# Per-tile down-products in the tail, and five pieces of the plan one unit later

## The edit

The output product, the third turn, the gate and up products of half 0, and the router product are each put one unit later; the router now shares a unit with a CT turn. In the tail, the down-product of each of the four token tiles goes to a bank of its own, with its own carry on VectorE and its own wait before its scatter. The carries are put between the steps of the slot table. The number of filler products before the slots goes from 24 to 28.

```diff
- (0, 9): [('OUTP', -1)],
+ (1, 0): [('OUTP', -1)],
  (1, 3): [('Y', 2)],
  (1, 5): [('CT', 0)],
- (1, 7): [('T3', -1)],
- (1, 8): [('GATE0', -1)],
- (1, 9): [('UP0', -1)],
- (2, 0): [('ROUTER', -1)],
- (2, 1): [('CT', 0)],
+ (1, 8): [('T3', -1)],
+ (1, 9): [('GATE0', -1)],
+ (2, 0): [('UP0', -1)],
+ (2, 1): [('ROUTER', -1), ('CT', 0)],
...
-WARM_NORM, WARM_SLOT = 16, 24
+WARM_NORM, WARM_SLOT = 16, 28
...
+        DOWNB = [POSTB, AVB, PREB, bank[1]]
...
             def down_scatter(b, par, j):
 
+                if b == B - 1:
+                    pool.wait_ge(s["last_rows"], j + 1)
+                elif j == 0:
+                    pool.wait_ge(s["post_free"], bank_uses("DOWN", b))
                 if j == 0:
-                    pool.wait_ge(s["post_free"], bank_uses("DOWN", b))
...
-            carry(B - 1, 1, tail_use("DOWN"))
+
+            def last_carry(j):
+                dve.wait_ge(s["last_down"], j + 1)
+                v.scalar_tensor_tensor(rows[1][:, j, P:2 * P], DOWNB[j][:, 0:P], 0.5, xres[:, B - 1, j],
+                                       ALU.mult, ALU.add).then_inc(s["last_rows"], 1)
+
+            last_carry(0)
             dve.wait_ge(s["table"], 6)
...
+            last_carry(1)
             dve.wait_ge(s["table"], 7)
...
+            last_carry(2)
             dve.wait_ge(s["table"], 9)
...
+            last_carry(3)
             dve.wait_ge(s["table"], 13)
...
                 elif name == "DOWN":
                     post_bank(n)
                     pe.wait_ge(s["last_hid"], 2)
-                    down_products()
+                    for j in range(TILES):
+                        for c in two:
+                            last = mm(DOWNB[j][:, 0:P], hid[:, c, P * j:P * j + P], down_t[:, c], c == 0, c == 1)
+                        last.then_inc(s["last_down"], 1)
...
             keep_warm(WARM_SLOT)
-            pe.wait_ge(s["post_free"], tail_use("DOWN") + 1)
+            pe.wait_ge(s["last_rows"], TILES)
```

More of the change, by code:

```diff
@@ L395, in build @@
             route score_tanh expert_in tanh_g place_ready numbered
-            rows_sent0 rows_sent1 pads_sent pad_ready table table_ps table_ready last_inner last_sg last_hid
+            rows_sent0 rows_sent1 pads_sent pad_ready table table_ps table_ready last_inner last_sg last_hid last_down last_rows
             slot_in0 slot_in1 slot_in2 slot_in3 slot_in4 slot_in5 slot_in6 slot_in7 d_xt_ps d_xt_ready d_gu_ps d_tanh d_sg d_hid d_ht_ps d_ht_ready d_dn_ps
```

## The computation

```python
x = x + L0_attn(layernorm(x))        # 64 splats
x = x + L0_ffn(layernorm(x))         # ternary weights
x = x + L1_attn(layernorm(x))        # causal, 16 heads, 4 key heads, then Wout and bout
x = x + L1_ffn(layernorm(x))         # below

logits = x @ w_router.T              # 16 experts, the best one for each token
scores = sigmoid(logits) * one_hot(top_1(logits))
gate, up = split((scores * x) @ gate_up_proj[e])
expert_out = (up * silu(gate)) @ down_proj[e]
shared = silu(x @ w_gate.T) * (x @ w_up.T) @ w_down.T
out = shared + expert_out
```

## The kernel as it stood

| what | value |
|---|---|
| median of 3 runs | 666.89 us (666.03 to 667.75) |
| the profiled execution | 665.07 us, span 663.2 us |
| PE busy | 565.3 us (85%) |
| DVE busy | 447.8 us (68%) |
| ACT busy | 345.7 us (52%) |
| POOL busy | 241.3 us (36%) |
| granted TensorE clock, mean | 0.948 |

### Its profile

How to read it: one execution, slowest core, us unless ns; L and a number is a source line. 1 busy time by engine, 2 the same in 40 slices (tenths; PEclk the granted TensorE clock), 3 DMA queues, 4 the chain that set the end, 5 groups by cost and what they waited for, 6 DMA issues and landing times. The chain is left out here.

```text
span 663.2 us, 14571 instructions
## 1 busy us (share of the span) xinstructions
PE 565.3 (85%) x5023; PEld 322.2 (49%) x5028; DVE 447.8 (68%) x1310; ACT 345.7 (52%) x759; POOL 241.3 (36%) x299
## 2 busy tenths in 40 slices
PE   1798977897899989989899989989998884999993
PEld 1355633353454554544544544544543442566662
DVE  6266873677778878878878868878885251455552
ACT  4332752654675675675665565675665510344441
POOL 6563316312204334334334334234331312255553
PEclk9996999959999999999989989999998988899997
DMA  6800000014024034043033024024010506333330
GB/s 169 296 4 8 1 1 0 1 61 73 2 78 58 2 109 59 2 124 43 2 119 48 1 95 73 3 97 70 2 35 2 159 31 145 86 99 103 100 92 12
DMA packets 36553, 40.91 MB, mean 62 GB/s; under 512 B 5900, under 2 KB 29801, under 8 KB 36482
## 3 DMA queue, kind: packets, MB, share of 16 engines
q1 hardware_dynamic: 32434, 32.74, 20.3%
q0 software_dynamic: 3040, 6.32, 2.9%
q10 hardware_dynamic: 1008, 0.92, 0.6%
HBM read 24.27 MB, written 16.41 MB: 61 GB/s over the span
## 5 line engine op out<-in xcount | busy, mean ns | idle before, releaser
L857 ACT ACTIVATE stage<-bank 128x512 f32<-128x512 f32 x320 | 182.2, 597 | 108.7 <-PE bank L1458 108.5
L1458 PE MATMUL bank<-k,q 48*128 48x128 bf16 (+3 forms) x512 | 126.2, 313 | 17.2 <-ACT stage L857 9.1
L1458 PE MATMUL bank<-q,k 50*128 50x384 bf16 (+3 forms) x512 | 123.6, 311 | 0.0
L1179 DVE TENSOR_REDUCE blocks<-bank 128x4 f32<-128x512 f32 x128 | 84.8, 684 | 32.6 <-PE bank L1458 31.5
L1174 DVE TENSOR_REDUCE rowmax<-bank 128x1 f32<-128x512 f32 x128 | 84.0, 682 | 23.9 <-PE bank L1458 23.8
L1782 PE MATMUL bank<-stage,vv 128*32 128x512 f32 (+3 forms) x1024 | 92.3, 457 | 0.0
L1458 PEld LDWEIGHTS bank<-k,q 48*128 48x128 bf16 x512 | 36.6, 95 | 90.8 <-DVE blocks L1179 34.0
L1458 PE MATMUL bank<-causal,pick 64*128 64x128 bf16 (+1 forms) x320 | 75.1, 236 | 0.0
L1458 PE MATMUL bank<-causal,identb 64*128 64x256 bf16 (+2 forms) x320 | 75.1, 236 | 0.0
L1458 PE MATMUL bank<-causal_t,pick 64*128 64x128 bf16 (+1 forms) x320 | 73.7, 233 | 0.0
L1458 PE MATMUL bank<-causal_t,identb 64*128 64x256 bf16 (+2 forms) x320 | 73.3, 233 | 0.0
(11 more groups left out here) (261 smaller groups left out, 1195.5 us busy)
## 6 DMA issues: line engine op xcount, KB each, us to landing
stage<-expert_rows SPq DMA_DIRECT2D x47, 128.5 KB, 2.1
q<-q_parts SPq DMA_DIRECT2D x14, 384.0 KB, 6.4
gate_up<-in_gate_up SPq DMA_DIRECT2D x1, 4096.0 KB, 13.9
q_parts<-qt SPq DMA_DIRECT2D x7, 384.0 KB
k<-k_parts SPq DMA_DIRECT2D x14, 192.0 KB, 7.3
xres<-in_x SPq DMA_DIRECT2D x8, 256.0 KB, 3.9
q_parts<-qt SPq DMA_DIRECT2D x7, 256.0 KB
expert_rows<-pad_rows SPq DMA_DIRECT2D x10, 128.5 KB, 3.7
```

The source lines that it names most:

```text
L857: a.activation(w_ring[u][:], bank[score_bank(b, kv, u)][:], ACT.Exp).then_inc(s["exp_done"], 1)
L1179: v.tensor_reduce(four, filled[:].rearrange("p (n c) -> p n c", n=TILES), AX, ALU.max).then_inc(s["max_done"], 1)
L1458: mm = lambda o, l, r, start=True, stop=True: t.matmul(o, l, r, start=start, stop=stop)
```

## Forecast, written ahead of the run

It took a chain of small steps across engines to set the end, and TensorE to run in program order in the bodies: 666.89 - 2.0 (tail) - 0.4 (clock) + 0.5 (bodies) = 664.99, about 665.0 us, range 662.0 to 668.0.

## Timing with the edit

The edit cost 1.2% of the run time.

The changed kernel took 675.46 us (median of 10 runs, 669.09 to 679.76) against 666.46 us (10 runs, 664.43 to 668.91): a ratio of 1.0116, 95% interval 1.0081 to 1.0152. It is slower. The ratio is that of the means without slow runs, 674.1 against 666.4 us: of the changed kernel the two at 679.39 and 679.76 us, over 1.5% above its fastest, are left out, and its profiled execution, at 679.45 us, is such a run too.

What follows compares the result with a forecast made beforehand.

Steps and rivals of the forecast that it cites:

- The tail, forecast as 2.0 us gained: After the last attention unit: earlier scatters were to bring the end 2.0 us forward, as slot loads also wait for pad rows.
- The first step: In the tail: products and carries by token tile let the first scatter start about 2.7 us earlier.
- the other condition of the slot loads: In the tail: slot loads also wait for pad rows, issued until 554.13, whose data shares the DMA engines with the scatters.
- The clock, forecast as 0.4 us gained by a shorter pause before the slots: Before the slots: TensorE's clock falls less in a shorter pause, an estimated 0.4 us gained.
- The bodies, forecast as 0.1 us lost each: Seven bodies with a previous batch: 0.1 us lost in each, near 0.5 us in all.
- The CT turn behind the up-product would wait 0.4 us.: In each such body: VectorE frees the up-product's bank about 1 us later, so the CT turn waits some 0.4 us.
- One unit more before the third turn would hide 0.3 us of its wait for GpSimd.: In each such body: one unit more between hides about 0.3 us of the third turn's 0.47 us wait for xn.
- the tail's terms: In the tail: 3.25 us of products and a 0.69 us carry become about 0.8 and an estimated 0.3 us.
- The slower outcome that the prediction did name: CT turn waits over 0.7 us longer in every body, pads hide the tail's gain: about 669.5 us; chance of slower 0.17.

## Afterwards

### Why the prediction was wrong

**The main cause.** The forecast was 665.0 us, a little faster; the change made the kernel 1.2% slower, because the seven bodies with a previous batch became 1.0 us longer each at full clock (50.20 us against 49.21; read from five of them, the other two are taken to be like them), of which TensorE stands idle for nearly all. The costly part is that two PSUM banks are now needed again too soon. The up-product's bank is taken by the CT turn (TensorE's transposing of the next shifts) one unit later instead of two, and TensorE waits 0.38 us for VectorE to read it. The router's bank is freed by VectorE one unit nearer to the gate product that takes it, and TensorE waits 0.29 us. With the CT turn put one unit later and VectorE's two router steps put back where they were, and everything else of the change kept, a body took 49.27 us and the kernel 666.10 us against 665.66 us, a ratio of 1.0002 (0.9966 to 1.0037). These two waits account for 0.67 of the 0.93 us that came back; 0.25 us more is TensorE's busy time, which fell from 44.48 to 44.23 us in the new order of pieces. Why that order is shorter was not isolated.

**The tail, forecast as 2.0 us gained: wrong.** The first step, that products, carries and scatters by token tile start the first scatter 2.7 us earlier, held only for the clock of the row it was read from. Where the 16 products ran at 0.59 or 0.60 of the full clock and took 3.15 or 3.25 us, the scatter came 3.0 us earlier after the last inner product (1.97 us against 4.94); where they ran at 1.00 and took 2.02 us, 1.7 us (1.98 against 3.71). The step that failed was to count 2.0 us of it toward the end. I had named the pad rows as the other condition of the slot loads and not worked out when they land. In the kernel before, the loading queue stood 5.1 us for the pad rows and only 0.3 us longer for the scatters, so that no more than 0.3 us was to be had (0.2, 0.2 and nothing in the three other traces with the old tail). From the last inner product to the first slot load it took 14.3 to 16.2 us in the four traces with the old tail and 14.2 to 15.7 us in the four with the new one. The new tail with the old plan took 665.99 us against 666.22, a ratio of 1.000 (0.9964 to 1.0036). The Trainium skill, on the page "DMA: Bandwidth & Descriptors", section "Issuing engines are not separate DMA queues", says that transfers from all issuing engines share the same DMA engines and interleave. That fits here as far as it goes: the nine pad issues of one queue took 9.94 to 10.27 us in the four traces with late scatters and 10.56 to 10.84 us in the four with early ones. So the earlier scatters seem to slow the pad rows, by about half a microsecond; which share of the lost gain that is was not isolated.

**The clock, forecast as 0.4 us gained by a shorter pause before the slots: wrong.** The pause of TensorE before the first slot was 5.0 to 6.6 us in the four traces with the old tail and 6.6 to 8.0 us in the four with the new one. The filler products start earlier (3.8 us after the last inner product against 5.2, both with the down-products at full clock), since the slot table no longer stands on VectorE behind a carry that waits for all products, but the slot loads do not. In all eight traces the first 4 us of the slots ran at a granted clock of 0.50.

**The bodies, forecast as 0.1 us lost each: wrong by a factor of ten.** The sum was 0.4 us more of waiting at one turn, 0.3 us less at another, and nothing else. Three things have to be taken apart.

- *The CT turn behind the up-product would wait 0.4 us.* Right in mechanism: 0.38 us, by the reasoning used, that VectorE reads the bank only after the next row maximum. The size is partly luck: in the profile before, the bank is free at 309.70 and wanted at 310.49, and 1 us later, as the working has it, gives a wait of 0.2 us. The page "PSUM — Partial Sum Buffer" of the Trainium skill, section "Engine vs sequencer instructions", says that VectorE's queue is strictly first in, first out and that matmuls keep program order; the trace agrees, since VectorE starts on the up half, at 317.98 us, only when the row maximum of 317.38 with its 0.69 us is nearly through, and TensorE starts no other product in those 0.38 us.
- *One unit more before the third turn would hide 0.3 us of its wait for GpSimd.* There was no unit more: the output product, from which GpSimd's xn comes, was moved by one unit as well, so that the two are eight units apart in both plans. The third turn starts 0.15 us after xn is ready in both (261.76 against 261.61 after, 254.48 against 254.33 before). Its wait did go, all 0.47 us of it, but TensorE stands just ahead of it instead. There the wait had covered another: the next score unit's bank is freed by an exponential on ScalarE, and with the third turn out of the way TensorE waits 0.42 us there. The gain was 0.05 us in place of 0.3. With the output product left in place and only the four pieces behind it moved, the exponential was already waited for, 0.42 us, and the body took 50.20 us.
- *What the sum left out.* The gate of half 1 waits 0.29 us for the router's bank, the second-layer turn 0.13 us more (0.40 against 0.27), and the CT turn at (1, 5) 0.30 us more (1.15 against 0.85), since VectorE's part of the output product now falls just ahead of the reading that this turn waits for. These three, 0.72 us in all, the sum put at nothing. The prediction looked only at the piece with a visible new neighbour, and not at each next use of each moved bank. The output product's own gain, 0.18 us that it no longer waits for ScalarE, is smaller than that. Moved alone it also made the third turn wait 1.06 us, and a body took 51.23 us against 50.70 of before, both with a fall of the clock. That kernel took 678.19 us against 666.22, at lower mean clocks.

Two sums were also loose, without deciding anything: the tail's terms add up to 2.8 us and not 2.7, and 0.1 us in each of seven bodies to 0.7 and not 0.5.

The slower outcome that the prediction did name, a CT turn that waits over 0.7 us longer together with a tail hidden by the pad rows, had the two right places and the wrong size in the first: 0.38 us there, and the rest spread over four other waits.

What stays open: the ratio of 1.0116 stands for 7.7 us, the medians differ by 9.0 us, and the bodies at full clock explain seven. In the two profiles, the clock fell in two of the five bodies before and in three after, at 1.5 us each, and it also fell in the prologue of one and not of the other. In the other traces it fell in two of five with the plan of before (the new tail alone) and in two to five with the pieces moved, but also in four of five with the two costly waits taken away, where the time was that of before. Whether the change brings such falls or they come by chance is not settled.

### What to carry to other kernels

When a piece is moved in a static plan, list for its bank the piece before and the piece after, and for each the place of the instruction on the other engine that frees it; for the up-product a distance of two units was free here, and one cost 0.38 us in every body. When several pieces move at once, check which distances really change: here the product and the turn that depends on it moved together, and nothing was gained between them. A wait that is taken away is only worth what the next condition of the following instruction leaves: before counting it, look for what else that stretch would have waited for. And where a load waits for several transfers, work out when each lands before speeding up one of them. A product's time read from one row is the time at that row's clock (3.25 us at 0.59 here, 2.02 us at 1.00).

### What the runs showed of the hardware that was not expected

The granted clock falls in some bodies and not in others of the same kernel: in the body from 298.63 us of the kernel before, the mean over 331.0 to 335.5 us is 0.62, with whole microseconds at 0.50 (1.2 GHz of 2.4), while the same stretch of the body before it, 281.79 to 286.29 us, ran at 1.00.

```profile
331.00:335.50 4.50, 4.18 (x38) 1.53 (x33) 3.37 (x9) 2.50 (x5) 2.08 (x3) 0.62 0.05 17
```

```profile
281.79:286.29 4.50, 4.18 (x58) 2.06 (x56) 4.40 (x10) 3.85 (x8) 2.09 (x3) 1.00 0.05 16
```

Each such fall made the body 1.5 us longer (50.70 against 49.21). Ahead of it TensorE had stood 1.20 us for an exponential, but it had done so in the body without a fall too. The ten runs of the new tail with the old plan lie between 660.20 us at a mean clock of 0.949 and 669.25 us at 0.934, so that 1.0 us a body was read far more surely from one body's period than from the medians of four runs.
